# GpSimd's subtraction of the low weight parts: six instructions instead of one, and no wait for the norms

## The edit

The subtraction of a half panel is issued as six instructions of 384 columns, the last of which signals that the low part is ready. The wait `low_after` on GpSimd is gone: in the four joins it was on the end of the layer norm, and for the last two panels of layer 2 on the end of the first head norm.

```diff
     def subtract(self, pool):
         pool.wait_ge(*self.high_ready.at)
-        pool.tensor_tensor(self.low, self.load.ap, self.high, ALU.subtract).then_inc(*self.ready.by)
+        for c in range(KC):
+            cut = slice(c * COLS, (c + 1) * COLS)
+            ins = pool.tensor_tensor(self.low[:, cut], self.load.ap[:, cut], self.high[:, cut], ALU.subtract)
+        ins.then_inc(*self.ready.by)
...
     def p(self, pool):
         wait_all(pool, self.after)
-        wait_all(pool, self.low_after)
         for part in self.parts:
             part.subtract(pool)
         yield 0.0
...
         first_experts = PanelParts(S, k, [PANELS["l0_w1"], PANELS["l0_w1"] + 1, PANELS["l0_w2"]], expert_buffers,
-                                   after=[joined[0]], low_after=[joined_norms[0]]).parts
+                                   after=[joined[0]]).parts
...
-            qkv1 = PanelParts(S, k, [PANELS["l1_wq"], PANELS["l1_wq"] + 1], later_buffers, after=[mix1.done],
-                              low_after=[nrm.done]).parts
+            qkv1 = PanelParts(S, k, [PANELS["l1_wq"], PANELS["l1_wq"] + 1], later_buffers, after=[mix1.done]).parts
...
-                    qkv2 = qkv2 + PanelParts(S, k, [PANELS["l2_qkv"] + i for i in (4, 5)], later_buffers,
-                                             low_after=[normed2[0].done]).parts
+                    qkv2 = qkv2 + PanelParts(S, k, [PANELS["l2_qkv"] + i for i in (4, 5)], later_buffers).parts
```

More of the change, by code:

```diff
@@ L345, with __init__ @@
     time = 0.0
-    def __init__(self, lane, k, panels, buffers, after=(), low_after=()):
+    def __init__(self, lane, k, panels, buffers, after=()):
         super().__init__(lane)
-        self.after, self.low_after = after, low_after
+        self.after = after
         self.parts = [SplitPanel(lane, k, panel, buffers) for panel in panels]
@@ L2984, in build @@
             t2b = join(tok(20), [g2.done, mix2.done])
-            qkv2 = PanelParts(S, k, [PANELS["l2_qkv"] + i for i in range(2)], later_buffers, after=[joined[-1]],
-                              low_after=[joined_norms[-1]]).parts
+            qkv2 = PanelParts(S, k, [PANELS["l2_qkv"] + i for i in range(2)], later_buffers, after=[joined[-1]]).parts
             sx2 = SplitActivation(S, u(2), later_high, later_low, after=[t2b.done])
@@ L3113, in build @@
             EX, RK = 8, 16
-            qkv3 = PanelParts(S, k, [PANELS["l3_wq"], PANELS["l3_wq"] + 1], later_buffers, after=[joined[-1]],
-                              low_after=[joined_norms[-1]]).parts
+            qkv3 = PanelParts(S, k, [PANELS["l3_wq"], PANELS["l3_wq"] + 1], later_buffers, after=[joined[-1]]).parts
             sx3 = SplitActivation(S, u(2), later_high, later_low, after=[t3b.done])
```

## The program it belongs to

```python
def _layernorm(x, axis=-1, eps=1e-05):
    m = jnp.mean(x, axis=axis, keepdims=True)
    v = jnp.var(x, axis=axis, keepdims=True)
    return (x - m) / jnp.sqrt(v + eps)
# layer 0: 8 experts, hidden 384:  gelu(x @ w1[e] + b1[e]) @ w2[e], two best of 8 weighted
# layer 1: q, k, v = norm(h) @ Wq, norm(h) @ Wk, norm(h) @ Wv
# layer 2: q, k, v = split(x @ qkv_w + qkv_b); q and k normalized in each head of 64
# layer 3: q, k, v = split(x @ Wqkv.T + bqkv + low-rank adapters)
```

## The kernel as it stood

| | |
|---|---|
| median of 3 runs | 1711.99 us (1708.62 to 1712.95) |
| the profiled execution | 1714.99 us, span 1712.8 us |
| TensorE busy | 1507.0 us (88%), mean granted clock 0.929 |
| VectorE / ScalarE / GpSimd busy | 948.2 (55%) / 494.1 (29%) / 559.1 us (33%) |
| L293 GpSimd subtract, 128 x 2304 | x34, medians 5.12 and 5.18 us |
| L1703 GpSimd multiply, 128 x 512 | x36, mean 1.04 us |
| stretch 760 to 862 us (experts) | TensorE busy 101.38 of 102 us |

### Profiler output for the unedited kernel

One profiled execution on the slowest core, in us unless ns is written; L12 is line 12 of the kernel. 1 busy time (PEld: TensorE's weight loads), 2 busy tenths in 40 slices (PEclk: granted clock), 3 DMA queues, 4 the chain that ended last, 5 costly groups with the idle time before them and its releaser, 6 DMA issues. The chain is left out here.

```text
span 1712.8 us, 17121 instructions
## 1 busy us (share of the span) xinstructions
PE 1507.0 (88%) x6750; PEld 1098.7 (64%) x6765; DVE 948.2 (55%) x1451; ACT 494.1 (29%) x881; POOL 559.1 (33%) x194
## 2 busy tenths in 40 slices
PE   6999987869988899979999889999997798768898
PEld 3576644546767666769976749555756657536674
DVE  5632869981016699674535641743357755884414
ACT  0004774540018766344400011300202120331013
POOL 0002866870007689356700024200005420000332
PEclk9999997879999899989999599999998998979999
DMA  4334312403333335264223043024343013211400
GB/s 173 146 122 147 102 37 70 151 28 138 114 122 124 123 126 203 102 239 149 98 88 148 0 158 119 10 83 176 119 165 118 13 40 129 70 51 40 184 0 19
DMA packets 30463, 181.73 MB, mean 106 GB/s; under 512 B 4640, under 2 KB 5152, under 8 KB 13736
## 3 DMA queue, kind: packets, MB, share of 16 engines
q1 hardware_dynamic: 30384, 180.64, 29.4%
HBM read 167.25 MB, written 0.79 MB: 98 GB/s over the span
## 5 line engine op out<-in xcount | busy, mean ns | idle before, releaser
L498 PE MATMUL bank<-panel,arena 128*128 128x384 f32 x1392 | 474.5, 493 | 10.8 <-DVE arena L2194 2.8
L1078 POOL TENSOR_TENSOR arena<-arena 128x1536 f32<-128x1536 f32 (+1 forms) x96 | 322.9, 3386 | 280.8 <-ACT arena L1048 280.4
L498 PEld LDWEIGHTS bank<-panel,arena 128*128 128x128 f32 x1392 | 265.2, 192 | 183.1 <-issue 6.6
L423 PE MATMUL bank<-arena,panel 128*128 128x256 f32 x1116 | 267.0, 390 | 21.3 <-ACT arena L2536 13.8
L423 PEld LDWEIGHTS bank<-arena,panel 128*128 128x128 f32 x1116 | 215.8, 195 | 60.2 <-issue 13.2
L1048 ACT ACTIVATE arena<-bank 128x512 f32<-128x512 f32 x384 | 202.6, 603 | 132.2 <-PE bank L1011 90.9
L1096 DVE TENSOR_REDUCE arena<-arena 128x32 f32<-128x2048 f32 x96 | 219.4, 2286 | 4.3 <-POOL arena L1078 1.1
L1011 PE MATMUL bank<-gate_pairs,gate_stack 128*128 128x512 f32 x384 | 166.2, 526 | 34.2 <-ACT arena L1048 30.3
L647 POOL TENSOR_TENSOR small_g<-small_g,exponents 128x2 f32<-128x2 f32 (+1 forms) x12 | 15.3, 1276 | 544.1 <-DVE small_g L703 532.9
L1011 PEld LDWEIGHTS bank<-gate_pairs,gate_stack 128*128 128x128 f32 x384 | 78.8, 210 | 82.4 <-ACT arena L1048 39.4
L2496 DVE COPY arena<-bank 128x384 f32<-128x384 f32 x52 | 28.7, 557 | 165.6 <-PE bank L498 165.5
(11 more groups left out here) (356 smaller groups left out, 2311.4 us busy)
## 6 DMA issues: line engine op xcount, KB each, us to landing
panel<-in_panels SPq DMA_DIRECT2D x128, 1152.0 KB, 5.9
row_pair<-in_rows SPq DMA_DIRECT2D x15, 384.0 KB, 8.7
row<-in_rows SPq DMA_DIRECT2D x12, 384.0 KB, 6.1
gate_stack<-node_high SPq DMA_DIRECT2D x16, 192.0 KB, 2.8
gate_stack<-node_low SPq DMA_DIRECT2D x16, 192.0 KB, 3.2
gate_stack<-query_high SPq DMA_DIRECT2D x32, 96.0 KB, 2.3
gate_stack<-query_low SPq DMA_DIRECT2D x32, 96.0 KB, 2.2
arena<-in_x SPq DMA_DIRECT2D x2, 768.0 KB, 5.6
```

The source lines that it names most:

```text
L423: mm = pe.matmul(ps, w[:, c, o * P:(o + 1) * P], x[:, c, :], start=start, stop=stop)
L498: mm = pe.matmul(ps, x[:, c, t * P:(t + 1) * P], w[:, c, :], start=start, stop=stop)
L1078: pool.tensor_tensor(z, z, q, ALU.mult).then_inc(*self.multiplied[i].by)
```

## On the chip

Faster: a run takes 1.1% less time than it did.

The changed kernel took 1689.78 us in the median of 4 runs (1687.06 to 1691.52), the kernel before 1710.3 us beside it: a ratio of 0.9886, 95% interval 0.9856 to 0.9916, 20.5 us less (the interval is 14.4 to 24.6 us). A later, larger set of the same two kernels gave 1690.32 against 1707.49 us, ratio 0.9904 (0.9881 to 0.9926), 17.2 us less.

The account below looks back on a forecast made before the run. Where the change acts, TensorE was taken to wait for VectorE, itself held by GpSimd's long instructions. Gains of 3.3, 1, 3.5, 2.4 and 3.6 us, experts 0, summed to 13.8 us: about 1698 us, range 1691 to 1708.

Parts of the forecast that it names:

- The wait and its size: Layer 2 join: VectorE waits for GpSimd's instruction in progress, at most about 0.85 us with six; split about 3.1 instead of 8.06.
- The normalizing pair: At a join, GpSimd starts 1.4 us earlier, so two normalizing instructions queue behind one piece each: about 1.3 us lost.
- The sum of the stretches with changed waits: Joins of layers 0 to 3 gain 3.3, 1, 3.5 and 2.4 us, layer 2 head norms 3.6: 13.8 us.
- The joins of layers 0, 2 and 3: TensorE idle 6.05, 6.19 and 3.66 us while waiting for VectorE; gains of 3.3, 3.5 and 2.4 us.
- The head norms of layer 2: One multiply stretched to 6.63 us falls to 2.6, less 0.85 for the first norm's last multiply: gain 3.6 us.
- The experts are bound by TensorE: 0: In the experts TensorE is busy 101.4 of 102 us, so the change gains 0 there.
- The level that the sum started from: Whole kernel: 13.8 us subtracted from 1711.99 us, the median of three runs, to give about 1698 us.
- The strongest way to the other side: VectorE gets in only between panels; normalizing waits up to 5 us at four joins: about 1720 us; chance of slower 0.07.

## Looking back

### Why the prediction came out right in direction and too small in size

The main cause: VectorE and GpSimd take turns by whole instructions wherever both work within SBUF, reductions excepted. With a panel in one instruction VectorE's turn came up to 4.9 us late (a multiply took 6.63 us, 1.76 alone), with six instructions at most 0.9 us late in the rows read. With the cut alone, waits kept, the kernel took 1683.59 instead of 1707.58 us; with the waits alone dropped it took 1727.09. The split of the activation (VectorE's subtraction of its low part) fell from 8.06 us to 2.63 in the join of layer 2. The gain in the joins and head norms is the cut's; starting without the norms is a cost there that the cut makes small.

The step that failed is the one that put the stretches without a changed wait at nothing, the experts first of all: they and the end of layer 3 gave 5.2 us more through TensorE's granted clock. The sum also started from a level that was 4.5 us too high.

- **The wait and its size: right.** The prediction read from the row of the split that VectorE gets in between two GpSimd instructions, and gave about 3.1 us for the split. It took 2.63 us in layers 2 and 3, and 3.43 and 3.49 in layers 0 and 1. With pieces of 768 columns it took 4.18 us in layer 2: the wait goes with the length of the piece.
- **The normalizing pair: right.** The two instructions that normalize in a join, which GpSimd now starts beside, were given 1.3 us more; measured 1.34 (2.61 instead of 1.27). With the cut but the waits kept the pair stayed at 1.27.
- **The sum of the stretches with changed waits: 13.8 us forecast, 12.2 measured** (138.2 to 126.0, mean of two profiles each). They are the joins of the four layers and, in layer 2, the first products and the head norms. The joins of layers 0, 2 and 3 gave 2.5, 2.6 and 1.5 us instead of 3.3, 3.5 and 2.4. In all three the logits, 24 narrow matmuls ahead of the first product, took 5.3 us instead of 3.0, 2.85 and 2.85, at a granted clock of 0.50, after TensorE had been idle for about 3 us (3.2, 2.8, 2.9) behind the longer norm where it had been idle for 1.5 to 2 us. In layer 2 the product follows them 1.6 us after the split has ended. The sum had left the logits as they were. With the waits kept and only the cut made, the idle times were the old ones and the logits took 3.0, 4.3 and 2.85 us, so the longer idle is not the only thing that slows them. The products of layer 2 ahead of the first head norm gave 1.1 us, which the sum had at nothing.
- **The head norms of layer 2: 3.6 forecast, 3.2 measured, and near by luck.** I had priced one multiply of the second norm (6.63 us to 2.6) less 0.85 for the last multiply of the first; these figures make 3.2 and not 3.6, an error in the sum. The two multiplies came as priced (2.51 us, and 0.79 more), but other terms that cancel were left out. I had missed that the first norm had an instruction on 24 columns that waited 4.98 us (now 0.91), a gain of 4.1. I had also not counted that each of the other instructions within SBUF but the reductions now waits 0.7 to 0.9 us where most had waited for nothing, nor that GpSimd's own two panels stretch to 16.2 us and delay its inverse root by 0.8 us.
- **"The experts are bound by TensorE: 0": this step failed.** They are bound by TensorE, busy 101.4 of 102 us, but at a clock that is not constant. They took 111.3 and 111.5 us before, 107.8 and 107.8 after. The granted clock in the 10 us from 16 us after the first product was 0.66 before and 1.00 after, in both profiles of each. 0.66 is a mean: about 6.8 of the 10 us at the lower level (1.2 GHz) and the rest at 2.4, which costs 3.4 us, an estimate from the two levels. In the kernel before with nothing but keep-warm matmuls put into TensorE's idle time in the join ahead, the experts took 108.2 us and the kernel 3.7 us less. Another 1.6 us came from the end of layer 3, where the granted clock of the last 50 us was 0.97 before and 1.00 after. That stretch took 104.8 us in all four profiles without the waits and 106.4 in all four with them, so it goes with the dropped waits. Together 5.2 us that the sum had at zero, against the 1.6 by which the stretches with changed waits fell short. The stretch from the head norms of layer 2 to the join of layer 3 gave 1.2 us in both pairs of profiles, but a kernel with the same instructions there took 225.3 us instead of 221.9, so that difference isn't shown to be the change's.
- **The level that the sum started from: 4.5 us too high.** The sum subtracted from 1711.99 us, the median of three runs. The kernel before took 1707.49 us in a later set of 17 runs and 1707.58 in one of 19. From 1711.99 the measured terms (12.2, 3.6 and 1.6 us) would give 1694.6, inside the range of 1691 to 1708; from 1707.5 they give 1690.1, beside the measured 1689.78 and 1690.32. So the clock term and the starting level together put the time below the range, and neither would have done it alone.
- **The strongest way to the other side** was GpSimd's pieces following so closely that VectorE gets in only between panels, at 1720 us. It did not come. With whole panels and no waits it did, at 1727 us, and there the two normalizing instructions waited for a panel each, 10.69 us, where I had said up to 5.

What stays open: the 12.2 and 5.2 us make 17.4, and the two comparisons gave 20.5 and 17.2, which fits. But the time up to the first norm, where nothing is changed, ranged from 722.4 to 734.2 us over all profiles, so a single pair of profiles (26.6 us apart in span) says little of the total. Why the changed kernel escapes the lower clock at 16 us into the experts is shown by no run here: with the cut alone (1.71 us idle ahead of the first product) they took 111.7 us, with the waits alone dropped 111.2, and with three pieces and no idle time there 111.4. Nor is it shown how the dropped waits raise the clock at the end of layer 3. Whether the cut alone is faster than the change as a whole isn't settled either: 0.9862 (0.9831 to 0.9892) against 0.9904 (0.9881 to 0.9926), intervals that overlap, though its stretches with changed waits sum to 6.0 us less.

### What to carry to other kernels

Where GpSimd works beside VectorE in SBUF, the length of one GpSimd instruction bounds the wait of every short VectorE instruction (here at most 0.9, 1.6 and 4.9 us beside instructions of 1.0, 1.8 and 5.2 us). Look in the timeline for VectorE instructions far longer than the same form alone, the tiny ones too, and cut GpSimd's instruction, paying its fixed cost, before shifting waits. A stretch in which TensorE is always busy is not fixed in time: when the work or the idle time ahead of it changes, read its granted clock, and give the range room for it (here 111.4 or 107.8 us for the same products). Take the level that a forecast starts from out of more than three runs when single runs of one program differ by more than 15 us. And take the trace apart into stretches between equal instructions: ahead of the first changed one, the difference is that of the run, not of the change.

### What the runs showed of the hardware that was not expected

- One program reached its first norm at 734.21 us in one profile and at 726.67 in another; its total ranged from 1696.82 to 1712.95 us over 17 runs, and from 1697.18 to 1715.84 over ten others.
- A VectorE instruction on 16 columns takes 0.17 us alone and up to 0.94 us beside GpSimd's pieces, and a reduction of as many columns takes 0.17 us beside them. These rows are from the router of layer 0, the first from the kernel before, with GpSimd idle, the others from the changed kernel:

```profile
758.74 0.17 DVE L1385 TENSOR_TENSOR arena<-arena,rank 128x16 f32<-128x16 f32 x1
...
748.28 0.94 DVE L1387 TENSOR_TENSOR arena<-arena,rank 128x16 f32<-128x16 f32 x1
749.26 0.17 DVE L1388 TENSOR_REDUCE small_g<-arena 128x2 f32<-128x16 f32 x1
```

- GpSimd's subtraction costs 1.045 us for 384 columns back to back (12.54 / 12) and 5.18 for 2304: about 0.22 us for each instruction and 2.15 ns a column, an estimate from these two. The prediction's 0.77 to 0.85 us for a piece had taken that fixed part as nearly nothing.
